# A graph network on one core: layer 0's node stage runs beside the last scatters, and duplicates are marked by a weight column

## The diff under test

Edge stage: the groups 3 to 28 are scattered as they come, four steps after their gather; groups 0 to 2 are kept in SBUF and scattered at the end of the stage; the sums of 29 to 47 are spilled to HBM. The node stage's GpSimd scatters the remaining 20 groups (40 pairs), first group 48 and then the spilled ones, while the other engines go through the node blocks from the highest node down; a block waits for the number of pairs that it needs (`need0`, worked out at the start). h0 of all nodes is made by ScalarE in the edge stage, written to HBM and loaded again in the node stage. The zeros of `agg1` are written in the edge stage. Duplicates are found with a 97th message column, a weight that falls with the row, whose sum is compared with a limit, in place of VectorE's masked count. The add of the gathered part moves from TensorE's identity matmul to VectorE, the node stage's GpSimd arithmetic to ScalarE and VectorE, and both stages are unrolled. The cut diff:

```diff
+TAIL_LAG = 4
+LIVE0 = tuple(range(3, 29))
+KEPT0 = (0, 1, 2)
+SPILLED0 = tuple(g for g in range(EG - 1) if g not in LIVE0 and g not in KEPT0)
+ORDER0 = LIVE0 + KEPT0 + (EG - 1,) + SPILLED0
+FIRST_TAIL0 = 2 * (len(LIVE0) + len(KEPT0))
+PAIRS = 2 * EG
+NB = NG // 2
+BLOCK = 2 * W
+TOTS = 4
...
+def runs(order):
+    out, i = [], 0
+    while i < len(order):
+        n, step = 1, max(1, order[i + 1] - order[i]) if i + 1 < len(order) else 1
+        while i + n < len(order) and order[i + n] - order[i + n - 1] == step:
+            n += 1
+        out.append((order[i], step, n))
+        i += n
+    return out
...
+def scatter_pair0(pool, k, scattered, table, order, tot_of, at):
+    g, pair = order[at // 2], at % 2
+    if at:
+        for u in range(2):
+            pool.wait_ge(scattered[u], 16 * at)
+        settle_waits(pool, k.pool_mark)
+    for u in range(2):
+        j = 2 * pair + u
+        pool.indirect_dma_start(out=table, out_offset=bass.IndirectOffsetOnAxis(ap=k.scatter_row[:, g * G + j:g * G + j + 1], axis=0),
+                                in_=tot_of(g)[:, j, :], in_offset=None, compute_op=ALU.add).then_inc(scattered[u], 16)
+def tot0_of(k, g):
+    if g in KEPT0:
+        return k.kept0[:, KEPT0.index(g), :, :]
+    return k.tot0[:, g % 2, :, :]
...
-        msg = ph.sb("msg", [P, 2, G, C])
+        msg = ph.sb("msg", [P, 2, G, C1])
+        h0 = ph.sb("h0", [P, 2, 2 * G, C])
         efT = ph.sb("efT", [C, 2, W])
         S = ph.sb("same_dst", [P, 2, G, 2 * P])
-        tot = ph.sb("tot", [P, 2, G, C])
-        junk = ph.sb("junk", [P, G, 2 * P], BF16)
-        first = ph.sb("first_mask", [P, 2, 2 * P])
...
+                for t in range(EG + 4):
+                    if 1 <= t <= 6:
+                        zeros("agg0", 4 + (t - 1) * (ZN - 4) // 6, 4 + t * (ZN - 4) // 6, agg0_zeroed)
+                    if 8 <= t < 8 + ZN1:
+                        zeros("agg1", t - 8, t - 7, agg1_zeroed)
+                    if t == 8:
+                        sp.dma_start(d["h1"][:, NT:TILES, :], zero[:, 0:(TILES - NT) * C].rearrange("p (t c) -> p t c", c=C)).then_inc(agg1_zeroed, 16)
+                    g = at(t, 4)
+                    if g in SPILLED0:
+                        i = SPILLED0.index(g)
+                        sp.wait_ge(tot_out, g + 1)
+                        sp.dma_start(d["tots"][:, i, :], k.tot0[:, g % 2, :, :].rearrange("p t c -> p (t c)")).then_inc(spilled[g % 2], 16)
+                    g = at(t, 0)
+                    if g is not None:
+                        if g >= 2:
+                            sp.wait_ge(bn_made, g - 1)
+                        sp.dma_start(k.R[:, tiles(2 * g, 2 * G), :], d["x"][:, tiles(2 * g, 2 * G), :]).then_inc(x_in[g % 2], 16)
+                        if g >= 2:
+                            sp.wait_ge(ef_made, g - 1)
+                        sp.dma_start(ea4T[:, g % 2, :], d["ea4T"][:, span(g * W, W)]).then_inc(ea4_in[g % 2], 16)
+                    g = at(t, 1)
+                    if g is not None:
+                        if g >= 2:
+                            sp.wait_ge(pre_made, g - 1)
+                        sp.dma_start(eaT[0:C, g % 2, :], d["eaT"][:, span(g * W, W)]).then_inc(ea_in[g % 2], 16)
+                        if g >= 2:
+                            sp.wait_ge(S_made, g - 1)
+                        sp.dma_start(dr[:, g % 2, :], d["dst_row"][:, span(g * W, W)].broadcast_to([P, W])).then_inc(dr_in[g % 2], 16)
+                    g = at(t, 2)
+                    if g is not None:
+                        sp.wait_ge(efr_made, g + 1)
+                        sp.dma_start(d["efT"][:, span(g * W, W)], efT[:, g % 2, :]).then_inc(ef_out[g % 2], 16)
+                    g = at(t, 3)
+                    if g is not None:
+                        sp.wait_ge(h0_made, g + 1)
+                        sp.dma_start(d["h0"][:, tiles(2 * g, 2 * G), :], h0[:, g % 2, :, :]).then_inc(h0_out[g % 2], 16)
...
+                def gather(g, j):
+                    if j == 0 and g >= 4:
+                        pool.wait_ge(h_made, g - 3)
                         settle_waits(pool, k.pool_mark)
-                    pool.indirect_dma_start(out=xs[:, s, j, :], out_offset=None, in_=xrows,
-                                            in_offset=bass.IndirectOffsetOnAxis(ap=gidx[:, s, j:j + 1], axis=0)).then_inc(xs_in[s], 16)
-                def scatter(t, j):
-                    g = t.group(6)
-                    if j == 0:
-                        pool.wait_ge(tot_out, done(g))
-                        pool.wait_ge(sidx_made, done(g))
-                        if not t.again(6, 1):
+                    pool.indirect_dma_start(out=xs[:, g % 4, j, :], out_offset=None, in_=xrows,
+                                            in_offset=bass.IndirectOffsetOnAxis(ap=k.src_row[:, g * G + j:g * G + j + 1], axis=0)).then_inc(xs_in[g % 4], 16)
+                def scatter(g, pair):
+                    where = 2 * ORDER0.index(g) + pair
+                    if pair == 0:
+                        pool.wait_ge(tot_out, g + 1)
+                        pool.wait_ge(srow_made, g + 1)
+                        if where == 0:
                             pool.wait_ge(agg0_zeroed, 16 * ZN)
-                    if j == 2 or j == 0 and t.again(6, 1):
-                        for u in range(2):
-                            pool.wait_ge(scattered[u], pairs_landed(g, j // 2))
-                        settle_waits(pool, k.pool_mark)
-                    pool.indirect_dma_start(out=aggrows, out_offset=bass.IndirectOffsetOnAxis(ap=sidx[:, t.slot(6), j:j + 1], axis=0),
-                                            in_=tot[:, t.slot(6), j, :], in_offset=None, compute_op=ALU.add).then_inc(scattered[j % 2], 16)
-                def step(t):
+                    scatter_pair0(pool, k, k.scattered0, aggrows, ORDER0, lambda of: tot0_of(k, of), where)
+                for t in range(EG + TAIL_LAG):
                     for half in range(2):
-                        if t.live(6):
-                            for j in (2 * half, 2 * half + 1):
-                                scatter(t, j)
-                        if t.live(0):
+                        if at(t, TAIL_LAG) in LIVE0:
+                            scatter(t - TAIL_LAG, half)
+                        if t < EG:
                             for j in (2 * half, 2 * half + 1):
                                 gather(t, j)
-                steps(pool, step)
-                for u in range(2):
-                    pool.wait_ge(scattered[u], pairs_landed(EG))
+                for g in KEPT0:
+                    for pair in range(2):
+                        scatter(g, pair)
...
+                for g0, by, count in runs(ORDER0):
+                    some = view[:, g0:g0 + (count - 1) * by + 1:by, :, :]
+                    to = pair_max[:, 2 * c:2 * (c + count)].rearrange("p (g k) -> p g k", k=2)
+                    last = V.tensor_tensor(to, some[:, :, :, 0], some[:, :, :, 1], ALU.max)
+                    c += count
+                last.then_inc(need_dve, 1)
+                dve.wait_ge(need_pe, 1)
+                V.reduce_max(top[:, :], ps_pre[0][0:PAIRS, :, :].rearrange("p t c -> p (t c)")[:, 0:P], AX.X).then_inc(need_dve, 1)
+                dve.wait_ge(need_dve, 2)
+                V.tensor_scalar(reached, begin, top[:, :], turn[:, :], ALU.is_le, ALU.mult).then_inc(need_dve, 1)
+                dve.wait_ge(need_pe, 2)
+                V.reduce_max(last_turn[:, :], ps_ef[0][0:NB, 0:PAIRS], AX.X).then_inc(need_dve, 1)
+                dve.wait_ge(need_pe, 3)
+                V.tensor_scalar(k.need0[:, :], ps_ef[1][0:1, 0:NB], 1.0, None, ALU.add).then_inc(rows_made, 1)
+                dve.wait_ge(rows_made, PREPARED)
+                V.memset(eaT[C:C1, :, :], 1.0).then_inc(ones_made, 1)
+                dve.wait_ge(rank_made, 2)
+                V.tensor_scalar(first_limit[:, :], rank[:, :], FIRST_LIMIT, None, ALU.mult)
+                for s in range(2):
+                    V.tensor_copy(msg[:, s, :, C:C1], rank[:, :].rearrange("p (t o) -> p t o", o=1)).then_inc(ones_made, 1)
...
+                        for j in range(2 * G):
+                            V.bn_stats(bn[:, s, G + j, :, :], k.R[:, g * 2 * G + j, :])
+                        dve.wait_ge(xs_in[g % 4], 16 * G * (g // 4 + 1))
+                        for j in range(G):
+                            last = V.bn_stats(bn[:, s, j, :, :], xs[:, g % 4, j, :])
+                        last.then_inc(bn_made, 1)
...
-                        for j in range(G):
-                            n = (j % 2 + 1) * P
-                            at = (j // 2) * 2 * P
-                            last = V.scalar_tensor_tensor(junk[:, j, 0:n], dr[:, s, at:at + n], k.dst_f[:, span(g * G + j, 1)],
-                                                          first[:, j % 2, 0:n], ALU.is_equal, ALU.mult, accum_out=earlier[:, s, j:j + 1])
-                        last.then_inc(earlier_made, 1)
...
```

(228 more changed lines are left out.)

464 lines of the change are left out of this document (185 added, 279 removed).

## The computation

```python
def L0(h):                       # first layer
    ea  = edge_attr_96 @ W_edge.T + b_edge
    msg = relu(h[src] + ea)
    aggr = segment_sum(msg, dst, 50000)
    z = (1 + eps) * h + aggr
    return relu(z @ W1.T + b1) @ W2.T + b2

h = maximum(layernorm(x), 0);  x = x + L0(h)
h = maximum(layernorm(x), 0);  x = x + L1(h)   # second layer: messages from h[src], h[dst], edge features; batch norms; segment_sum
```

## Baseline

| what | value |
|---|---|
| time, median of 3 | 2067.05 us (2063.82 to 2069.45) |
| profiled execution, its time | 2070.41 us |
| profiled execution, its span | 2068.4 us, granted TensorE clock 0.718 |
| busy over the span | PE 69%, PEld 54%, DVE 50%, ACT 33%, POOL 70% |
| HBM | 171.26 MB read, 125.84 MB written, 144 GB/s |

### Its profile

How to read it: one execution, slowest core, us unless ns; L and a number is a source line. 1 busy time by engine, 2 the same in 40 slices (tenths; PEclk the granted TensorE clock), 3 DMA queues, 4 the chain that set the end, 5 groups by cost and what they waited for, 6 DMA issues and landing times. The chain is left out here.

```text
span 2068.4 us, 30143 instructions
## 1 busy us (share of the span) xinstructions
PE 1432.0 (69%) x7082; PEld 1112.0 (54%) x7082; DVE 1039.6 (50%) x4071; ACT 675.9 (33%) x1524; POOL 1443.4 (70%) x1291
## 2 busy tenths in 40 slices
PE   1876667766666268888848888888665556867981
PEld 0655555555555245555536777777543344547981
DVE  3455545555554169999933444444465552212430
ACT  1222222222222048888834444444200001112430
POOL 4488888888887577777563777777877787763333
PEclk9975555555555579999957888888766666766995
DMA  8754554555454255555444666666566653327982
GB/s 310 261 110 101 107 109 107 111 110 109 99 110 87 26 158 193 199 191 199 167 144 126 152 152 155 153 155 153 124 159 144 150 128 73 84 46 194 312 259 37
DMA packets 211617, 298.29 MB, mean 144 GB/s; under 512 B 82980, under 2 KB 146084, under 8 KB 211528
## 3 DMA queue, kind: packets, MB, share of 16 engines
q1 hardware_dynamic: 129208, 229.62, 35.0%
q0 software_dynamic: 75264, 48.33, 17.7%
q10 hardware_dynamic: 7056, 19.27, 2.5%
HBM read 171.26 MB, written 125.84 MB: 144 GB/s over the span
## 5 line engine op out<-in xcount | busy, mean ns | idle before, releaser
L345 POOL DMA_INDIRECT agg<-e_tot,e_scatter_idx x196 | 315.7, 1611 | 111.3 <-issue 59.2
L790 POOL DMA_INDIRECT agg<-layer_tot,all_scatter_row x144 | 232.9, 1617 | 83.9 <-issue 42.4
L331 POOL DMA_INDIRECT e_xs<-in_x,e_gather_idx x196 | 219.0, 1117 | 76.4 <-issue 40.6
L514 PE MATMUL e_ps_pre<-layer_w_e,e_eaT 97*128 97x96 f32 x392 | 129.2, 433 | 203.8 <-ACT e_h L478 178.7
L937 POOL DMA_INDIRECT e_h_src<-h,all_src_row x196 | 191.5, 977 | 65.3 <-issue 60.5
L937 POOL DMA_INDIRECT e_h_dst<-h,all_dst_row x196 | 188.3, 961 | 59.7 <-issue 56.1
L514 PEld LDWEIGHTS e_ps_pre<-layer_w_e,e_eaT 97*128 97x128 f32 x392 | 104.9, 328 | 217.8 <-ACT e_h L478 164.2
L531 PEld LDWEIGHTS e_ps_tot<-e_msg,e_same_dst 128*128 128x128 f32 x784 | 171.0, 330 | 75.7 <-issue 68.5
L531 PE MATMUL e_ps_tot<-e_msg,e_same_dst 128*128 128x96 f32 x784 | 182.5, 427 | 3.8 <-DVE e_same_dst L419 3.8
L1167 PE MATMUL e_ps_u<-all_w_node,layer_hold 97*128 97x96 f32 x784 | 134.0, 326 | 71.7 <-DVE layer_hold L993 71.0
L1155 PE MATMUL e_ps_tot<-e_msg,e_same_dst 128*128 128x97 f32 x784 | 167.0, 393 | 22.5 <-issue 22.5
(11 more groups left out here) (162 smaller groups left out, 3250.3 us busy)
## 6 DMA issues: line engine op xcount, KB each, us to landing
e_dst_row<-in_dst_row SPq DMA_DIRECT2D x98, 256.0 KB, 3.3
agg<-n_zero SPq DMA_DIRECT2D x49, 388.0 KB, 3.0
f_agg<-agg SPq DMA_DIRECT2D x49, 388.0 KB, 4.9
agg<-e_zero SPq DMA_DIRECT2D x32, 591.0 KB, 9.1
all_x<-in_x SPq DMA_DIRECT2D x49, 384.0 KB, 3.6
n_agg<-agg SPq DMA_DIRECT2D x98, 192.0 KB, 2.5
h<-n_h SPq DMA_DIRECT2D x98, 192.0 KB, 1.9
layer_hold<-h SPq DMA_DIRECT2D x98, 192.0 KB, 3.0
```

Of the source, the lines that this page charges most:

```text
L331: pool.indirect_dma_start(out=xs[:, s, j, :], out_offset=None, in_=xrows, in_offset=bass.IndirectOffsetOnAxis(ap=gidx[:, s, j:j + 1], axis ...
L345: pool.indirect_dma_start(out=aggrows, out_offset=bass.IndirectOffsetOnAxis(ap=sidx[:, t.slot(6), j:j + 1], axis=0), in_=tot[:, t.slot(6), ...
L514: T.matmul(ps_pre[s][:, j, :], eaT[:, s, j * P:(j + 1) * P], k.w_e0[:, :], start=True, stop=False)
L790: pool.indirect_dma_start(out=aggrows, out_offset=bass.IndirectOffsetOnAxis(ap=k.scatter_row[:, g * G + j:g * G + j + 1], axis=0), in_=tot ...
```

## On the chip

Faster: a run takes 2.6% less time than it did.

| what | before | after |
|---|---|---|
| median | 2067.45 us (2063.82 to 2069.45) | 2013.8 us (2008.94 to 2015.08) |
| ratio | | 0.9738 (0.9717 to 0.9759) |
| span of the profiled execution | 2068.4 us | 2011.5 us |
| edge stage ends (first instruction of the node stage) | 732 us | 666 us |
| node stage of layer 0 | 310 us | 319 us |

A forecast was written before the change was run, and what follows sets the result against it. GpSimd's scatter and gather chain was taken to bound the edge stage, VectorE the node stage. 83 us saved less 25 lost gave 2009 us, put at 2005 for the clock, with 8 in 10 between 1960 and 2045 us.

The forecast's parts named there:

- The main cause: Edge stage, layer 0: GpSimd's indirect DMA chain sets the pace; without 40 of 98 scatter pairs it ends 83 us earlier.
- First groups and live groups: Edge stage, layer 0: 100 us for the first seven groups, then 26 live groups at 14.8 us, 385 us.
- The reason given for the slower group: Edge stage, live groups: h0's writes and agg1's zeros join the traffic, 1.5 us more a group.
- Steps without scatters: Edge stage, layer 0: VectorE (about 7.5 us) or TensorE at half clock sets 8.5 us; 19 steps, 162 us.
- The node stage: 340 us forecast: Layer 0: steps of 3.3 us, 323 us, plus 15 us ramp; beside them 40 pairs at 7.8 us, 312 us.
- both would end close together: Node stage, layer 0: the engines' steps and the 40 pairs both end near 340 us, 25 us later than now.
- The clock did not rise: TensorE: its clock may rise where it is denser, so 2005 us was said instead of 2009.
- the sum: Whole kernel: edge stage 83 us earlier, node stage 25 us later, net 58 us off, 2009 us.

## Review

### Why the prediction was right, and which of its terms were off

**The main cause held.** The prediction said that GpSimd's chain of scatters and gathers sets the edge stage of layer 0, and that 40 scatter pairs taken out of it and run beside the node stage are worth more than they cost there. The whole kernel went from a span of 2068.4 to 2011.5 us. With 38 of these pairs put back into the edge stage, and all other parts of the change in place, it took 2114.0 us: the edge stage ended at 794 us instead of 666 and the node stage took 297 us instead of 319. The overlap is worth 128 us and costs 22. The rest of the change by itself costs 46 us against the kernel before (62 more in the edge stage, 13 fewer in the node stage, 3 fewer in layer 1; this rests on one execution, on a chip on which the kernel before took 2072.5 us). 128 less 22 less 46 makes 60 us; 57 were measured, as layer 1 took 3 us more with the overlap than without.

**First groups and live groups: 485 us forecast, 485 measured, for another reason than the one given and with some luck.** Live groups are those that are scattered in the edge stage as they come. The forecast was 100 us for the start and 26 groups at 14.8 us; the last live scatter ends at 485 us, with 15.5 us a group behind a start of 85 us. The two errors cancel. The reason given for the slower group was the added bytes, h0's writes and the zeros of agg1. (A group of before took 13.5 us, not the 13.3 from which the forecast started.) Moving all zeros behind the live groups left a group at 15.2 us, the same as in the run with 38 pairs put back, where the zeros stayed. Putting off only the second half of a step's transfers, by a wait for the first pair's landing and with the same bytes, brought it to 14.1 us and the ratio to before from 0.9738 to 0.9573. No run took h0's writes away, so how much the bytes themselves cost stays open; it is not most of the 2 us. The unrolled program issues all its plain transfers within 4 us, on top of a scatter that then lands late (after 6.0 us in one group looked at and 8.3 at most, where the median of all scatters is 3.3), and the chain waits for each landing. Of the 0.6 us that this run still has over the 13.5 of before, the trace shows where they lie and not why: GpSimd idles 1.0 and 0.9 us ahead of the two pairs of a group instead of 0.3 each, and its gathers are 0.6 us shorter.

The Trainium skill, "DMA: Bandwidth & Descriptors", section "Queues, rings and completion order", says that a transfer engine serves its queues in turn and that a completion is written only after every earlier write of that engine, across its queues. The late landing beside the burst (8.3 us at most, against 4.8 before) agrees with that; no run here separates the two parts of the statement.

**Steps without scatters: mis-sized, 8.5 us forecast, 10.2 measured.** The step of the prediction that failed is that VectorE's 7.5 us or TensorE's work alone would set the pace. Neither did: 7.35 us of TensorE and 2.86 us in which it stood idle while ScalarE worked form a ring, in which each waits for the other. With the feature matmul at the front of TensorE's step the ring opened, the step took 7.1 us and the kernel 1974.37 us, ratio to before 0.9531. From the last live scatter to the end of the stage the kernel after took 181 us where 162 were forecast.

**The node stage: 340 us forecast, 319 measured.** A pair took 7.15 us instead of 7.8, and a step of the other engines 2.8 us instead of 3.3. That both would end close together was right: VectorE is busy 96% of the stretch from 680 to 940 us and still waits 16.1 us for the last block, so the scatters end last. Where the edge stage was made 35 to 48 us shorter (the second half of the transfers put off, the masked count put back, the feature matmul moved), the node stage took 322 to 327 us and that wait was 21 to 22 us, so not all of such a gain reached the kernel's time; why the pairs then end later was not traced. The clock did not rise, as the prediction thought it might, where there are no scatters: the clock column says 0.50 there, and a matmul of the sums took 423 ns, 422 ns in the live groups. The two size errors, 19 us too few in the edge stage and 21 too many in the node stage, nearly cancel, and that is luck: the sum said 58 us off, and the span fell by 57. The 4 us that the forecast took off for the clock were wrong.

**The weight column is no part of the gain.** With VectorE's masked count put back beside it the kernel was not slower but took 1978.61 us, ratio to before 0.9537: steps without scatters stayed at 10.2 us, and the live groups fell to 14.0 us. The count also put off the load of the target rows by 1.5 us, which fits the burst above; that this delay alone made the gain was not tested in this run.

### What to carry to other kernels

Where a chain of dependent transfers sets the pace, look at when the plain transfers are issued against it, not only at how many bytes they move: here a wait on the chain's landing ahead of half of them gave 1.4 us of 15.5 back in each group. When the longest engine is taken off a stage, the next limit may be a ring through several engines of which none is busy 75%; follow one period in the time line before pricing it by the busiest engine. And measure an overlap with the overlap alone undone: here the gain of 57 us hid that the rest of the rewrite cost 46.

### What the runs showed of the hardware that was not expected

The granted clock in the stretches did not tell the speed of the matmuls. In the run with 38 of the 40 pairs put back into the edge stage, and in the kernel after, 200 to 300 us, where both do the same work:

```profile
200.00:300.00 100.00, 46.57 (x161) 34.16 (x160) 34.27 (x176) 39.55 (x102) 69.66 (x54) 1.00 0.60 155
```

```profile
200.00:300.00 100.00, 48.60 (x170) 36.19 (x169) 33.08 (x170) 37.82 (x98) 67.53 (x52) 0.50 0.61 162
```

The clock column says 1.00, that is 2.4 GHz, in one and 0.50, 1.2 GHz, in the other, but the feature matmul takes 1110 ns in both stretches, and the matmul of the sums 423 and 422 ns. The duration of one form of matmul was the surer sign here. The Trainium skill, "TensorE: Matmul & The Clock Gate", section "Seeing it yourself", warns that clock events in a trace can be unreliable on this chip; these two stretches agree.
